# Two-part transfers over 125 partitions, and indirect loads over all 128

## The edit

Each direct transfer whose partition side has 125 partitions, in the setup, in the relations stage and at the end of the last stage, is issued as two transfers, over partitions 0 to 111 and 112 to 124; the waits count twice the increments. The indirect loads of lane rows (25) and of end rows (50) take 128 indices instead of 125; the index tiles are filled beforehand, lanes with 0 and ends with the index of an empty row.

```diff
@@ -47,6 +47,7 @@
 ARENA = 19968
 LN_EPS = 1e-5
 assert NODE_P * NT == N and LANES * STEPS > EDGES and TAIL == RING // 2
+PARTS = ((0, 112), (112, 125))
 assert SLOT_BLOCKS % TURN == 0 and TURN == 2 * RING_T
 
 
@@ -137,7 +138,7 @@
     dsti = A[:, 2 * NT * D:2 * NT * D + STEPS].bitcast(I32)
     diag = A[:, 2 * NT * D + STEPS:2 * NT * D + STEPS + 256].rearrange("p (a l) -> p a l", a=2)
     dstf = K.keep
-    cg = K.arena[:P, 2 * NT * D + STEPS + 256:2 * NT * D + STEPS + 256 + GRP * STEPS].rearrange("p (s k) -> p s k", s=GRP)
+    cg = K.arena[:, 2 * NT * D + STEPS + 256:2 * NT * D + STEPS + 256 + GRP * STEPS].rearrange("p (s k) -> p s k", s=GRP)
 
     with nc.Block() as block:
         @block.sync
@@ -145,7 +146,8 @@
             sp.dma_start(dsti, K.in_dst).then_inc(loaded_e, 16)
             for g in range(NG):
                 tiles = slice(g * GRP, (g + 1) * GRP)
-                sp.dma_start(K.X[:P, tiles, :], K.in_x.rearrange("(p t) d -> p t d", t=NT)[:, tiles, :]).then_inc(loaded_x[g], 16)
+                for lo, hi in PARTS:
+                    sp.dma_start(K.X[lo:hi, tiles, :], K.in_x.rearrange("(p t) d -> p t d", t=NT)[lo:hi, tiles, :]).then_inc(loaded_x[g], 16)
             for dst, src in K.early_loads:
                 sp.dma_start(dst, src).then_inc(loaded_w, 16)
 
@@ -153,9 +155,10 @@
             sp.dma_start(K.dstf_dram, dstf[:]).then_inc(dstf_stored, 16)
             for g in range(NG):
                 sp.wait_ge(b_free, GRP * (g + 1) + GRP)
-                sp.dma_start(K.btab[:, g * GRP:(g + 1) * GRP, :], Ball[:, g * GRP:(g + 1) * GRP, :]).then_inc(b_stored, 16)
+                for lo, hi in PARTS:
+                    sp.dma_start(K.btab[lo:hi, g * GRP:(g + 1) * GRP, :], Ball[lo:hi, g * GRP:(g + 1) * GRP, :]).then_inc(b_stored, 16)
             stage_first_indices(nc, K, sp, K.in_src)
-            sp.wait_ge(b_stored, 16 * NG)
+            sp.wait_ge(b_stored, 16 * NG * len(PARTS))
 
         @block.gpsimd
         def _(pool):
@@ -174,7 +177,7 @@
                 if t >= GRP:
                     pool.wait_ge(cnt_used, t - GRP + 1)
                 nc.gpsimd.indirect_dma_start(cg[:, t % GRP, :], None, K.dstf_dram,
-                                             bass.IndirectOffsetOnAxis(ap=K.lane_i[:P, t:t + 1], axis=0)
+                                             bass.IndirectOffsetOnAxis(ap=K.lane_i[:, t:t + 1], axis=0)
                                              ).then_inc(K.landed[t % GRP], 16)
 
         @block.scalar
@@ -218,6 +221,8 @@
         def _(v):
             own = K.own_v = Own(v, K.dve_own)
             v.wait_ge(loaded_e, 16)
+            own.link(nc.vector.memset(K.lane_i[:], 0))
+            own.link(nc.vector.memset(K.end_i[:], EMPTY))
             own.link(nc.vector.tensor_copy(dstf[:], dsti))
             v.sem_inc(dstf_ready, 1)
 
@@ -237,7 +242,7 @@
 
             nc.vector.tensor_tensor(K.wB[:], K.wphi[:], K.wtheta[:], ALU.subtract).then_inc(wdiff, 1)
             for g in range(NG):
-                v.wait_ge(loaded_x[g], 16)
+                v.wait_ge(loaded_x[g], 16 * len(PARTS))
                 for t in range(g * GRP, (g + 1) * GRP):
                     own.step(nc.vector.bn_stats(K.S[:P, t, :], K.X[:P, t, :]))
             own.settle()
@@ -247,7 +252,7 @@
 
                 for u in range(GRP):
                     hold(v, K, K.landed[u], 16 * g + 16)
-                    nc.vector.tensor_scalar(cg[:, u, :], cg[:, u, :], K.node[:P, bass.ds(g * GRP + u, 1)], None,
+                    nc.vector.tensor_scalar(cg[:P, u, :], cg[:P, u, :], K.node[:P, bass.ds(g * GRP + u, 1)], None,
                                             ALU.is_le, ALU.add,
                                             accum_out=K.inlane[:P, bass.ds(g * GRP + u, 1)]).then_inc(cnt_used, 1)
             v.wait_ge(cnt_used, NT)
@@ -706,8 +711,8 @@
         u = t % GRP
         if t >= GRP:
             pool.wait_ge(m_used, t - GRP + 1)
-        nc.gpsimd.indirect_dma_start(K.G[:NODE_P, u, :], None, K.hist,
-                                     bass.IndirectOffsetOnAxis(ap=K.end_i[:NODE_P, t:t + 1], axis=0)
+        nc.gpsimd.indirect_dma_start(K.G[:, u, :], None, K.hist,
+                                     bass.IndirectOffsetOnAxis(ap=K.end_i[:, t:t + 1], axis=0)
                                      ).then_inc(K.landed[u], 16)
 
 
@@ -1123,10 +1128,11 @@
                     t = g * GRP + u
                     sp.wait_ge(act_full, t + 1)
                     sp.wait_ge(dve_free, 1 + t)
-                    sp.dma_start(K.htab.rearrange("(p t r) d -> p t (r d)", t=NT, r=E8)[:, bass.ds(t, 1), :].rearrange("p a n -> p (a n)"),
-                                 H[:, u, :]).then_inc(stored[u], 16)
+                    for lo, hi in PARTS:
+                        sp.dma_start(K.htab.rearrange("(p t r) d -> p t (r d)", t=NT, r=E8)[lo:hi, bass.ds(t, 1), :].rearrange("p a n -> p (a n)"),
+                                     H[lo:hi, u, :]).then_inc(stored[u], 16)
             for u in range(GRP):
-                sp.wait_ge(stored[u], 16 * NG)
+                sp.wait_ge(stored[u], 16 * NG * len(PARTS))
             sp.wait_ge(index_stored, 16)
             stage_first_indices(nc, K, sp, K.index1)
 
@@ -1143,7 +1149,7 @@
                 for u in range(GRP):
                     t = g * GRP + u
                     if not first:
-                        act.wait_ge(stored[u], g * 16)
+                        act.wait_ge(stored[u], g * (16 * len(PARTS)))
                     for c in range(2):
                         act.wait_ge(chunk_psum[c], t + 1)
                         copied = nc.scalar.copy(H[:, u, c * 512:(c + 1) * 512], PS[:P, 2 + c, :])
@@ -1194,7 +1200,7 @@
                         hold(v, K, xt_psum, t + 1)
                         normalised(t + GRP, u)
                     if not first:
-                        v.wait_ge(stored[u], g * 16)
+                        v.wait_ge(stored[u], g * (16 * len(PARTS)))
                     for c in (2, 3):
                         v.wait_ge(chunk_psum[c], t + 1)
                         nc.vector.tensor_copy(H[:, u, c * 512:(c + 1) * 512], PS[:P, 2 + c, :]).then_inc(staged_free if c == 2 else dve_free, 1)
@@ -1556,13 +1562,15 @@
                 sp.wait_ge(stored[u], 16 * TURNS)
             for g in range(NG):
                 for k in range(2):
-                    sp.dma_start(ys_node[:, k, g * GRP:(g + 1) * GRP, :],
-                                 K.node_ys[k * N:(k + 1) * N, :].rearrange("(p t) d -> p t d", t=NT)[:, g * GRP:(g + 1) * GRP, :]
-                                 ).then_inc(ys_in[g], 16)
+                    for lo, hi in PARTS:
+                        sp.dma_start(ys_node[lo:hi, k, g * GRP:(g + 1) * GRP, :],
+                                     K.node_ys[k * N:(k + 1) * N, :].rearrange("(p t) d -> p t d", t=NT)[lo:hi, g * GRP:(g + 1) * GRP, :]
+                                     ).then_inc(ys_in[g], 16)
             for g in range(NG):
                 sp.wait_ge(out_ready, GRP * (g + 1))
-                sp.dma_start(K.out3[:, g * GRP:(g + 1) * GRP, :], K.X[:P, g * GRP:(g + 1) * GRP, :]).then_inc(out_stored, 16)
-            sp.wait_ge(out_stored, 16 * NG)
+                for lo, hi in PARTS:
+                    sp.dma_start(K.out3[lo:hi, g * GRP:(g + 1) * GRP, :], K.X[lo:hi, g * GRP:(g + 1) * GRP, :]).then_inc(out_stored, 16)
+            sp.wait_ge(out_stored, 16 * NG * len(PARTS))
 
         @block.gpsimd
         def _(pool):
@@ -1838,7 +1846,7 @@
             turns(v, one)
             result(TURNS - 1, TURN - 1)
             for g in range(NG):
-                v.wait_ge(ys_in[g], 32)
+                v.wait_ge(ys_in[g], 32 * len(PARTS))
                 for k, (weight, done) in enumerate(((m1, first_added), (m2, out_ready))):
                     for t in range(g * GRP, (g + 1) * GRP):
                         if k:
```

## The computation

```python
xn = layernorm(x)
# layer 0: per edge relu(theta(x_dst - x_src) + phi(x_src)), maximum per destination
x = x + L0_gnn(xn, src, dst) + L0_mix(xn)
x = x + L0_ffn(layernorm(x))              # mixture of 8 experts, 2 of them picked
xn = layernorm(x)
# layer 1: h_all[node, relation] = xn @ W[relation], 8 relations;
# msgs = h_all[src, edge_type]; sum per destination
x = x + L1_gnn(xn, src, dst, edge_type) + L1_mix(xn)
x = x + L1_ffn(x)                         # each node's two experts, weighted and added
return x
```

## The kernel as it stood

| | |
|---|---|
| time, median of 3 | 3251.87 us |
| the profiled execution, span | 3262.2 us |
| TensorE matmul busy | 1170.3 us (36%) |
| VectorE busy | 1264.6 us (39%) |
| GpSimd busy | 1794.8 us (55%) |
| ScalarE busy | 465.3 us (14%) |
| DMA moved | 530.62 MB, mean 163 GB/s |
| `htab` stores | 25 of 1000 KB |
| `node_ys` loads, `x` loads, `btab` stores, output stores | 10, 5, 5, 5 of 625 KB |

### Profiler output for the unedited kernel

The page is one execution under the profiler, slowest core; times in us unless marked ns, Lnnn a source line. Parts: engine busy times, 40 slices in busy tenths (PEclk is TensorE's granted clock), DMA queues, the critical chain, the costliest instruction groups (busy, mean ns, idle before and its releaser), DMA issues. The chain is left out here.

```text
span 3262.2 us, 31149 instructions
## 1 busy us (share of the span) xinstructions
PE 1170.3 (36%) x4890; PEld 800.0 (25%) x4891; DVE 1264.6 (39%) x2766; ACT 465.3 (14%) x1463; POOL 1794.8 (55%) x1821
## 2 busy tenths in 40 slices
PE   3380691000553016988943001000018000215990
PEld 2130461000221006963423001000004000215990
DVE  5533433333444346441113343333334333621322
ACT  2240110000110013431112011000002001302430
POOL 3577777777677740000017777777776776143330
PEclk9685555555776557988977555555557555557995
DMA  5666666666566620026336666666666664312222
GB/s 168 193 207 208 205 208 205 211 207 207 186 207 208 204 85 30 0 27 149 133 138 211 207 207 208 206 206 206 207 201 197 207 206 139 133 51 73 71 63 121
DMA packets 217932, 530.62 MB, mean 163 GB/s; under 512 B 79844, under 2 KB 97770, under 8 KB 214637
## 3 DMA queue, kind: packets, MB, share of 16 engines
q0 software_dynamic: 99744, 245.21, 26.2%
q1 hardware_dynamic: 118146, 284.94, 25.0%
HBM read 263.80 MB, written 266.05 MB: 162 GB/s over the span
## 5 line engine op out<-in xcount | busy, mean ns | idle before, releaser
L352 POOL DMA_INDIRECT G<-htab,index_sb x808 | 779.0, 964 | 702.6 <-DMA index_sb<-index 455.3
L352 POOL DMA_INDIRECT G<-btab,index_sb x808 | 779.5, 965 | 270.9 <-issue 209.3
L365 DVE SCALAR_TENSOR_TENSOR G<-G,keep 128x256 f32<-128x256 f32 x808 | 391.9, 485 | 607.2 <-DMA G<-htab,index_sb 567.2
L365 DVE SCALAR_TENSOR_TENSOR G<-G,pen 128x256 f32<-128x256 f32 x808 | 391.7, 485 | 596.4 <-DMA G<-btab,index_sb 563.4
L1177 PE MATMUL PS<-arena,xTs 128*125 128x512 f32 x400 | 180.5, 605 | 22.2 <-ACT arena L1149 22.2
L1330 PE MATMUL PS<-ident,arena 128*128 128x128 f32 x1 | 0.5, 474 | 457.4 <-DVE arena L1365 457.4
L1584 POOL DMA_INDIRECT node_ys<-ys,XT x56 | 68.5, 1222 | 151.8 <-DVE ys L1822 151.8
L607 PE MATMUL PS<-arena 128*128 128x256 f32 x8 | 3.8, 651 | 339.2 <-DVE nrm L662 339.2
L1330 PEld LDWEIGHTS PS<-ident,arena 128*128 128x128 f32 x1 | 0.2, 184 | 457.7 <-DVE arena L1365 457.7
L1689 PE MATMUL PS<-xTs,G 128*128 128x128 f32 x896 | 111.6, 279 | 0.1
L382 PE MATMUL PS<-ident,G 128*128 128x128 f32 x4 | 1.3, 434 | 303.7 <-DVE G L365 303.7
(11 more groups left out here) (353 smaller groups left out, 2238.7 us busy)
## 6 DMA issues: line engine op xcount, KB each, us to landing
hist<-G SPq DMA_DIRECT2D x404, 512.0 KB
htab<-arena SPq DMA_DIRECT2D x25, 1000.0 KB
G<-btab,index_sb POOLq DMA_INDIRECT x808, 2.8
G<-htab,index_sb POOLq DMA_INDIRECT x808, 2.8
arena<-in_ffn_W_dram SPq DMA_DIRECT2D x2, 4096.0 KB
slots<-ys SPq DMA_DIRECT2D x4, 1799.0 KB, 35.1
XT<-slots SPq DMA_DIRECT2D x56, 128.5 KB, 2.1
arena<-node_ys SPq DMA_DIRECT2D x10, 625.0 KB
```

What stands on the lines that cost most here:

```text
L352: nc.gpsimd.indirect_dma_start(K.G[:, s, :], None, L.table, bass.IndirectOffsetOnAxis(ap=K.index_sb[:, s:s + 1], axis=0)).then_inc(K.lande ...
L365: nc.vector.scalar_tensor_tensor(K.G[:, s, :], K.G[:, (s - 1) % RING, :], L.factor[:, bass.ds(i * RING + s, 1)], K.G[:, s, :], L.op0, L.op ...
```

## On the chip

New time over old: 0.9596, so faster.

The changed kernel takes 3120.1 us (3117.26 to 3123.85) where the kernel before took 3252.13 us in the same runs: 132.0 us less, a ratio of 0.9596 (95% interval 0.9585 to 0.9607). The profiled executions span 3116.8 and 3262.2 us.

What follows compares the result with a forecast made beforehand. Direct transfers over 125 partitions were taken to run on five of sixteen DMA engines, limiting table stores and the last stage. Savings of 40 + 38 + 22 + 14 = 114 us gave 3138 us, range 3105 to 3172.

Steps and rivals of the forecast that it cites:

- Relations: Stage computing and storing the table: stores are the limit, 7.6 us each against TensorE's 7.2 us a tile; 40 us off.
- The drain of full buffers: End of the relations stage: five full buffers drain for about 36 us; with faster stores 4 us is left, 32 off.
- The pace of the tiles: Relations stage, before the drain: some 20 tiles go 0.4 us faster each, 8 us off.
- The end of the last stage: Ten loads and five stores, 9.6 MB, need 73 us at 131 GB/s; spread over more engines, 38 us off.
- the named bound: End of the last stage: once transfers are spread, 50 additions of 0.48 us bound it, 24 us.
- Setup: Loads of x, table store and lane rows: 14, 3 and 5 us off, 22 us in the sum.
- The loads and the table store: Setup: about 14 us off at the x loads and what queues behind them, 3 us at the last table store.
- The gathers of lane rows: Setup: 5 us off from the lane rows.
- Ends stages: Two stages gathering end rows: landing in 2.8 us instead of 4.2, 7 us off in each, 14 us together.
- the ring of five buffers: Ends stages: with five buffers and 25 gathers, the 1.4 us shorter landing counts five times, 7 us a stage.
- The gather stages: The two gather stages were expected not to change.
- The way to the other side: 112 rows stay on five engines and the 13 fall on one of those: 3342 us; chance of slower by over 0.2% 0.02.

## Looking back

### Why the prediction was right, and where steps of it missed

The forecast was 3138 us (range 3105 to 3172), a gain of 114 us; the kernel took 3120.1 us, a gain of 132.0. The main cause is the one it named: a direct transfer over 125 partitions is carried by five of the sixteen DMA engines, and a part of 112 by all. Before, the DMA share stood at 0.32 (5/16 = 0.31) at 134 GB/s while the table of the relations stage was stored; after, it reads 0.93 to 1.01 in the last stretch, where the loads and the output stores queue. With the transfers cut in two and nothing else changed, the kernel took 105.1 us less; with the indirect loads at 128 indices and nothing else changed it took 29.4 us less. Cut in two along columns, so that both halves kept 125 rows, the share stayed at 0.32 and the time was about that of the kernel with no cut (3237.27 beside 3231.17 us). With parts of 64 and 61 rows it took 3738.45 us: the stores of 61 rows moved at 24.5 GB/s, one engine's pace. The packets under 512 B of a transfer, five at 125 rows, became 29 with parts of 112 and 13 (16 + 13) and 17 with parts of 64 and 61 (16 + 1). The Trainium skill, page "DMA: Bandwidth & Descriptors", section "Why a DMA increments its semaphore by 16 and not by 1", states the rule: a transfer goes to the largest number of engines up to 16 that divides the slowest dimension of both its sides. The traces agree, by 0.32 of sixteen at 125 rows and by 24.5 GB/s at 61, and by the 29 and 17 small packets.

Point by point:

- *Relations, the stage that computes and stores the table: 40 us expected.* 48.9 us in the profiled executions, 44.3 with the transfers cut and the indirect loads left at 125. The drain of full buffers after TensorE's last tile went from 39.5 to 8.0 us, 31.5 less where 32 was expected. The pace of the tiles before it was mis-sized: 10.7 us instead of 8 (11.5 with the cut alone). From where TensorE resumes after its first stop to the last copy it took 147.5 us before and 136.8 after, 7.76 and 7.20 us a tile over 19 tiles, where the forecast had 7.6 and 7.2 for 20. The forecast left out the start of the stage: TensorE fills all five buffers and stops until the first store of the table has landed. It resumed 59.8 us into the stage before and 53.1 after, 6.7 us less. That is not the cut's doing: 6.2 us of it are the unchanged stores ahead of the table's, which took 43.1 us before, 36.9 after and 42.1 with the cut alone. They lie between 36.9 and 43.1 us in the seven traces, and what moves them stays open.
- *The end of the last stage, which loads, adds and stores: 38 us expected.* 40.7 us, from 76.2 to 35.5. The size is right, but the named bound is not: the forecast let VectorE's 50 additions limit the stage, at 0.48 us each, 24 us. Ten of them take VectorE 4.05 us, as one starts before the last has ended, so all take 20.2 us. VectorE waits 14.5 us for loads, 10.7 before the first addition and 3.7 between the five groups, and the chain of work that ended last runs through the loads until 8 us before the end. The loads thus still set the pace, now at 240 to 307 GB/s instead of 131. That additions and waits together take 24.0 us from the first to the last is luck.
- *Setup, which loads x, stores a table and gathers lane rows: 22 us expected.* 31.0 us. The loads and the table store gave somewhat more than was forecast (17 expected, 20.5 with the cut alone). The gathers of lane rows were mis-sized: 5 us expected, 10.6 with 128 indices and no cut. From the first to the last of those gathers it is 57.9 us in the kernel before and 47.1 with the indices alone. With the whole change each keeps GpSimd 0.95 instead of 1.21 us and lands in 4.9 instead of 7.9 us, and VectorE's wait for them fell from 21.2 to 7.6 us.
- *Ends stages, which gather the last row of each node: 7 us each expected.* 9.5 and 8.6 us. Here too the reason failed: the forecast let the landing time bind through the ring of five buffers that the gathered rows go to in turn, 5 x 1.4 us. The ring did not bind: in the first of the two stages, before the change, GpSimd stood idle for a buffer that VectorE had yet to free for only 0.6 us in all, and what set the pace was GpSimd's own 1.21 us a gather and 0.30 us between two. With 128 indices that is 0.95 + 0.30 us, so 24 steps give some 6.4 us. From the first to the last gather the stretch fell from 38.8 to 30.9 us, 7.9 less; with the last landing 1.4 us sooner that is 9.3 of the 9.5 us. That the size came near is luck.
- *The gather stages do not change.* They took 1052.2 and 1051.2 us, and 1047.5 and 1043.1.
- *The way to the other side, 3342 us, if the 112 rows stayed on five engines.* They did not. But the danger was real for other cuts: 64 and 61 rows cost 478 us over the kernel before.

What is missing from the forecast are thus about 9 us of the setup, 9 of relations (some 6 of them in the unchanged stores), 4 of the ends and 3 of the last stage. They add up to more than the 18 us between 114 and 132.0, since the profiled executions lie 145.4 us apart and the medians 132.0: the profiled one before spans 10 us more than the median of the timed ones, and more than any of them took.

Not settled: why 125 indices cost GpSimd more than 112, 120 or 128 was not tested apart. The time goes with the packets: 128 indices make 48 packets and keep GpSimd 0.95 us, 125 make 128 and 1.21 us, 127 make 528 and 2.55 us, which is 3.3 ns for each packet more in both steps. But 112 and 120 also make 48 and take 1.05 and 1.02 us, and no run changed the packets alone. Nor is it shown which engines carry a transfer: "five" and "one" come from the share, the pace and the count of small packets.

### What to carry to other kernels

Read the DMA share of a stretch together with its GB/s: a steady 0.32 with a queue of waiting transfers was here a count of engines, not a full memory, and a partition count such as 125 or 61 is the first thing to look at. The packets under 512 B check it: here a direct transfer had as many as the engines it is reckoned to use: five, 16 + 13 or 16 + 1. Cut such a transfer by partitions into a multiple of 16 and a small rest, as 112 and 13 here, and not into parts such as 64 and 61; cutting along columns gained nothing. For indirect loads, fill the index tile up to 128 with a harmless row rather than stopping at 125.

### What the runs showed of the hardware that was not expected

- Sixteen engines do not carry 16/5 of what five carry: five moved 134 GB/s (26.8 each), all sixteen at a share near 1 moved 240 GB/s when loading rows of 5 KB from `node_ys`, 307 with the output stores beside them, and 336 in the setup from 40 to 60 us.
- An indirect load of 127 rows of 1 KB took GpSimd 2.55 us and landed in 9.7 us, where 128 rows took 0.95 and 2.7 us: one row less lands 7 us later, and goes out in 528 packets instead of 48.
- The packets under 512 B of the hardware queue go with the engines of a direct transfer: 1200 more of them for 50 transfers cut into 112 and 13 rows, 600 more for 64 and 61, as 5, 29 and 17 a transfer give.
- The two halves of the change were independent: 20.5 + 10.6 us of the setup's 31.0 us, though both act on the same chain of x loads and lane gathers.
